# Four graph layers on one core: indirect element writes in pairs that both land before the next pair

**Profile.** How to read it: one execution, slowest core, us unless ns; L and a number is a source line. 1 busy time by engine, 2 the same in 40 slices (tenths; PEclk the granted TensorE clock), 3 DMA queues, 4 the chain that set the end, 5 groups by cost and what they waited for, 6 DMA issues and landing times.

```text
span 6568.8 us, 61396 instructions
## 1 busy us (share of the span) xinstructions
PE 3436.5 (52%) x19159; PEld 3148.7 (48%) x19160; DVE 2836.2 (43%) x3813; ACT 1676.7 (26%) x2774; POOL 2872.8 (44%) x2780
## 2 busy tenths in 40 slices
PE   0414021111113999995444444437413999959697
PEld 0314021111103899994333334326402988949697
DVE  8432000000001544456666767688921434444345
ACT  0002010000001554541000000013221645636365
POOL 1667777666664000005676777617875000020300
PEclk9957555555556999996555555569855999979898
DMA  9984020000002585853333333317302836848686
GB/s 361 343 346 128 1 63 19 19 22 18 18 15 80 180 276 189 276 177 99 88 85 87 85 88 86 86 42 215 115 19 71 276 126 206 278 131 283 196 280 196
DMA packets 589169, 931.29 MB, mean 142 GB/s; under 512 B 99379, under 2 KB 359433, under 8 KB 582550
## 3 DMA queue, kind: packets, MB, share of 16 engines
q1 hardware_dynamic: 464722, 701.52, 34.2%
q10 hardware_dynamic: 42484, 162.22, 6.2%
q0 software_dynamic: 81744, 64.83, 4.4%
HBM read 692.69 MB, written 235.58 MB: 141 GB/s over the span
## 4 chain that ended last, share of the span: by engine, by line
PE 35%; another core or an unknown queue 27%; issue 11%; DVE 11%; POOL 6%; DMA 5%; ACT 2%; ACTq 2%; DVEq 1%; SPq 0%; POOLq 0%
PE banks L904 28%; POOL cells L574 5%; DMA cells<-queue_i 4%; PE banks L827 3%; ACTq L721 2%; DVE Z L1396 1%; PE banks L986 1%; ACT wides L679 1%; DVE work L1501 1%; PE banks L958 1%; POOL work L604 1%; DVE Z L1399 1%; DVE Z L1401 1%; DVE Z L1302 1%
## 5 line engine op out<-in xcount | busy, mean ns | idle before, releaser
L904 PE MATMUL banks<-wides,rows 128*128 128x384 f32 (+2 forms) x11040 | 2157.4, 356 | 1701.7 <-issue 1155.3
L904 PEld LDWEIGHTS banks<-wides,rows 128*128 128x128 f32 x11040 | 2007.7, 196 | 1847.0 <-issue 1383.9
L1263 DVE CAST wides<-big 128x768 fp32r<-128x768 f16 (+3 forms) x1429 | 813.0, 570 | 2768.7 <-remote 1340.4
L604 POOL DMA_INDIRECT work<-tab,stage x832 | 889.8, 1069 | 1284.8 <-ACT stage L757 1030.9
L679 ACT CAST wides<-big 128x768 fp32r<-128x768 f16 (+2 forms) x1037 | 832.0, 804 | 2087.7 <-remote 1118.2
L574 POOL DMA_INDIRECT cells_b<-queue_i x784 | 814.0, 1038 | 313.3 <-issue 309.9
L574 POOL DMA_INDIRECT cells<-queue_i x784 | 800.2, 1021 | 322.0 <-issue 236.6
L958 PE MATMUL banks<-V,work 128*128 x1664 | 362.0, 405 | 443.1 <-ACT work L759 340.1
L631 POOL DMA_INDIRECT V<-tab,nodei x100 | 97.5, 975 | 1094.5 <-DMA tab<-X 770.9
L958 PEld LDWEIGHTS banks<-V,work 128*128 128x128 f32 x1664 | 335.0, 308 | 480.6 <-issue 480.6
L677 ACT ACTIVATE wides<-big 128x768 fp32r<-128x768 f16 (+1 forms) x392 | 342.5, 874 | 315.1 <-PE banks L904 180.1
(11 more groups left out here) (313 smaller groups left out, 3084.8 us busy)
## 6 DMA issues: line engine op xcount, KB each, us to landing
big<-cells SPq DMA_DIRECT2D x490, 416.0 KB
big<-cells SPq DMA_DIRECT2D x441, 384.0 KB
big<-cells_b SPq DMA_DIRECT2D x300, 384.0 KB
cells_b<-work ACTq DMA_DIRECT2D x50, 1600.0 KB
gathered<-work SPq DMA_DIRECT2D x104, 512.0 KB
work<-gathered SPq DMA_DIRECT2D x104, 512.0 KB, 4.9
big<-cells_b SPq DMA_DIRECT2D x100, 416.0 KB
cells<-work ACTq DMA_DIRECT2D x98, 416.0 KB, 15.2
```

Source lines behind the costliest of these rows:

```text
L604: pool.indirect_dma_start(msg[:, j, u, :], None, tab[0][:, :], bass.IndirectOffsetOnAxis(ap=stage[:, j * U + u:j * U + u + 1].bitcast(U32) ...
L904: last = pe.matmul(banks[:, 4 * (w % 2) + j, 0:(z - a) * P], rows2[:, s, part * D:(part + 1) * D], wides[:, q % QUEUE, (a - start) * P:(z ...
L1263: dve.tensor_copy(wides[:, (2 * m + 1) % QUEUE, 0:(z - a) * P], halves[:, m % HALVES, a * P:z * P]).then_inc(s_wided, 1)
```

**Old kernel.**

- median of 3 runs: 6574.68 us (6566.03 to 6575.9)
- the profiled execution, its time / its span: 6570.6 us / 6568.8 us
- mean granted TensorE clock: 0.74
- TensorE busy (matmul): 3436.5 us (52%)
- VectorE busy: 2836.2 us (43%)
- ScalarE busy: 1676.7 us (26%)
- GpSimd busy: 2872.8 us (44%)
- writes into `cells`, L574: x784, 800.2 us busy, mean 1021 ns, starts 132.4 to 1285.8 us
- writes into `cells_b`, L574: x784, 814.0 us busy, mean 1038 ns, starts 1291.0 to 5034.5 us

**Reference program.**

```python
edge_index = stack([src, dst])
x = layernorm(x + L0(x, edge_index))               # GCN, three layers: out[dst] += norm * (h @ W)[src]
x = layernorm(x + L1(x, edge_index, edge_weight))  # attention, softmax over each node's incoming edges
x = layernorm(x + L2(x, edge_index))               # SAGE, two layers: mean over incoming edges
x = layernorm(x + L3(x, edge_index))               # mean over outgoing edges, two layers
```

**Patch.**

`AHEAD` is the number of semaphores over which the writes are dealt in turn. Before, write `n` waited for the landing of write `n - 4`. With the change, there are two semaphores, and before each even write GpSimd waits for both, so for all writes so far. The fetch of the next piece's record is issued ahead of a piece's third write, not its fifth. The waits of other engines on all writes go over two semaphores.

```diff
-AHEAD = 4
+AHEAD = 2
...
                     for u in range(PIECE):
                         n = b * PIECE + u
-                        if n >= AHEAD:
-                            pool.wait_ge(s_scat[k][n % AHEAD], 16 * (n // AHEAD))
+                        if n and n % AHEAD == 0:
+                            for r in range(AHEAD):
+                                pool.wait_ge(s_scat[k][r], 16 * (n // AHEAD))
                         if u == AHEAD:
                             if b and k == 0:
                                 pool.sem_inc(s_written, 1)
```

**Forecast.** GpSimd's paired writes ahead of the gathers, with the product still crawling beside them, were taken to bound the kernel: 6,575 + 1,050 - 40 + 185 - 10 = 7,760 us, taken as 7,700, range 7,150 to 7,880 us.

**After the run.** New time over old: 1.0345, so slower.

The changed kernel takes 6798.99 us (median of 8 runs, 6790.83 to 6805.31), the kernel before 6572.05 us beside it: ratio 1.0345, 95% interval 1.0334 to 1.0357, so 227 us slower. The prediction gave 7,700 us (range 7,150 to 7,880); the other side that it weighed was 6,500 us.

What follows compares the result with a forecast made beforehand.

Steps and rivals of the forecast that it cites:

- the other side: Writes ahead of the gathers: pauses lift the crawl, 900 us of product hide, total about 6,500 us; chance of faster 0.12.
- The pace of the pairs: GpSimd's writes ahead of the gathers: 4.2 us per pair against 2.55, slower overall; chance of slower 0.86.
- the crowded start: GpSimd's writes until about 480 us: one landing takes 7.35 us, so 8.6 us per pair; some 81 writes out by then.
- The step that failed: Matrix product beside the writes: strips still crawl, so longer writing hides only some 28 more, worth 40 us.
- The prediction's sum: Whole kernel: 6,575 + 1,050 - 40 + 185 - 10 = 7,760 us, taken as 7,700.
- The end of the writes: Writes ahead of the gathers: they end near 3,130 us, not 2,079, adding 1,050 us.
- The same step again behind the gathers: Last 224 writes, behind the gathers: add 185 us where TensorE is busy 36 of 266 us, less 10.

**Why the prediction was wrong.**

**The main cause.** Waiting for both writes of a pair slows GpSimd's 1,344 writes ahead of the attention's gathers from mostly 1.27 to 2.08 us each in calm, and more under load. The last of them starts at 3,463 us in place of 2,080, and the gathers, which GpSimd issues behind them, start 472 us later. With pairs on these writes alone the kernel took 7017 us, 7.3% over the kernel before. The same gaps in GpSimd's issuing end a slow pace of the other engines (the crawl), which gives 245 us back behind the gathers: with pairs on the last 224 writes alone the kernel took 6283 us, 3.75% under. The difference of the two is 3.56%, where the whole change measured 3.45%, the 227 us.

**The pace of the pairs was right, and with it the direction.** That the writes ahead of the gathers would make the kernel slower was forecast and came. 4.2 us per pair was forecast in calm, 4.15 us was measured. In the crowded start 8.6 us was forecast; 8.9 to 9.2 us were measured (the chain's waits for successive pairs begin at 257.22, 266.45 and 275.30 us). By 480 us 83 writes were out, where 81 were forecast.

**The step that failed.** In the kernel before, while GpSimd writes, a strip of the matrix product takes 22.4 us. The prediction's sum kept this crawl beside the pairs, and so let the longer writing hide only 40 us of product: "If strips still crawl, the longer stretch hides only some 28 more of them, worth 40 us at the quick pace." They did not crawl. In the changed kernel TensorE was busy for 751 of the 805 us from 2,095 to 2,900 us, with GpSimd writing all the while, and TensorE had nothing left to do ahead of the gathers from 2,887 us on, 578 us before the first of them. In the kernel before, about 900 us of products stood behind the writes. So of the 1,384 us by which the writes end later only 472 us reach the gathers, where 1,010 us were forecast. The end of the writes was mis-sized too, at 1,050 us later (3,130 us); with its true value the same sum would have given some 8,095 us, further off.

**The same step again behind the gathers.** 185 us more, less 10, was forecast for the last 224 writes. The stretch from the last gather to the first quick product became 245 us shorter, since the products of layer 2 no longer wait out the writes at 22.4 us per strip but run beside them (TensorE is busy for 380 of the 388 us from 5,272 us on, with GpSimd writing until 5,817 us), and the writes themselves are needed only by layer 3.

**What the case for the other side lacked.** The rival was named with the right mechanism, "the pauses lift it", and given 0.12 for its side. It priced the end at 6,500 us, from writes that end near 3,130 us. They ended at 3,465 us: with quick products beside them the writes went at 2.90 us each (278 in 805 us), not 2.1, which is some 220 of the 335 us; the rest lies in shorter stretches of product before (23 writes from 785 to 860 us are 3.2 us apart) and isn't divided further. 335 us more, one to one into the start of the gathers, make 6,835 us of the 6,500, near the measured 6,799. The cure for the crawl slows the writes: their pace beside quick products is not that of calm. That a delay of the last write goes one to one was shown by moving 56 writes behind the gathers: 113 us earlier.

**What the rows would have told.** The crawl was read as a price of writing, which longer writing would prolong. But one row spoke against that. The kernel before has a stretch with quick products while GpSimd writes. Its window from 540 to 615 us and, for the crawl, one from 1,300 to 1,500 us (length; busy us of TensorE, its weight loads, VectorE, ScalarE and GpSimd; granted clock, DMA share, GB/s), and three of GpSimd's writes in the first:

```profile
540.00:615.00 75.00, 69.94 (x359) 65.82 (x360) 36.20 (x54) 39.23 (x47) 59.06 (x51) 0.94 0.87 280
...
1300.00:1500.00 200.00, 31.59 (x72) 20.64 (x72) 5.95 (x9) 7.48 (x9) 139.66 (x144) 0.50 0.09 20
...
577.95 1.01 POOL L574 DMA_INDIRECT cells<-queue_i  x1 [0.30 <-issue]
579.27 1.22 POOL L574 DMA_INDIRECT cells<-queue_i  x1 [0.30 <-issue]
580.79 1.21 POOL L574 DMA_INDIRECT cells<-queue_i  x1 [0.30 <-issue]
```

Writing and quick products can go together, so writing as such wasn't the price. GpSimd idles 0.30 us between the writes there, as in the crawl; what differs is that each takes longer to issue beside the strips, so that they are 1.53 us apart on average and not 1.27. TensorE had also just come out of a wait of 162 us, so this stretch alone doesn't say what frees it.

**What the crawl looks like.** ScalarE's timeline of the kernel before, in a stretch where GpSimd issues its last writes:

```profile
4813.75 0.40 ACT L649 ACTIVATE X<-Z,stat 128x128 f32<-128x128 f32 x1 [1.20 <-issue]
4815.16 0.20 ACT L649 ACTIVATION_READ_ACCUMULATOR X<-Z,stat 128x1 f32 x1 [1.01 <-issue]
4816.57 0.40 ACT L649 ACTIVATE X<-Z,stat 128x128 f32<-128x128 f32 x1 [1.22 <-issue]
4817.97 0.20 ACT L649 ACTIVATION_READ_ACCUMULATOR X<-Z,stat 128x1 f32 x1 [1.00 <-issue]
```

Instructions that need no wait start 1.40 us apart here (a few others in the stretch 0.7 us); a little earlier, the same two followed each other within 0.3 us. So these don't wait for data. TensorE's records look different. A strip has 8 matrix multiplications and 8 weight loads, in two groups, and each group runs in a burst, with a hole behind it:

```profile
1302.07 1.65 PE L904 MATMUL banks<-wides,rows 128*128 128x384 f32 x4 [9.52 <-issue]
1313.18 1.86 PE L904 MATMUL banks<-wides,rows 128*128 128x512 f32 x4 [9.47 <-issue]
```

The groups are 11.2 us apart, and 8 x 1.40 us are 11.2 us; two groups make the 22.4 us, the distance of two strips in that kernel's chain. The signal that a group's last product raises comes 8.6 us after its recorded end (median of 78 groups from 1,000 to 1,900 us) and 0.01 us after it in the quick stretch from 2,300 to 2,800 us; the casts of ScalarE and VectorE wait for this signal, and TensorE's next group for a cast. So in the product stretch it is TensorE that is slow, and the other two wait for it. That TensorE, too, gets one instruction per 1.40 us fits these numbers, but it is worked out, not shown by a run.

The Trainium skill has a rule that bears on this, in "Runtime: NRT & Kernel Launch", section "Instruction fetch mechanics": each engine streams its instructions through a transfer queue of its own, in blocks of 256 instructions, and this is mostly hidden. By that, a disturbed instruction stream would be a place to look. The trace speaks against it for the pace itself. The instruction queues of the kernel before, from 880 to 2,095 us (packets, MB, share of the DMA engines' time):

```profile
q8 instruction: 4, 0.07, 0.0%
q14 instruction: 10, 0.08, 0.0%
```

From 1,025 to 1,165 us the trace lists not one instruction packet, and the strips go by 22.4 us apart all the same, so they aren't spaced by the wait for one. Which resource the issuing of indirect writes takes from the others stays open. Something that only VectorE and GpSimd share is no explanation, as ScalarE and TensorE crawl too.

**What to carry to other kernels.**

Where an engine shows idle time that the profile can't name while GpSimd issues indirect transfers, look at the distance of plain instructions that wait for nothing; if it is the same for all of them and goes with the writes, the stage may pay for how densely GpSimd issues, and a gap there can be worth more than it costs. Price such a gap on both sides of the meeting point: it delays what waits for the last transfer and frees what runs beside it, and only the later of the two counts. Here the best of the runs were those that keep the gaps short: two under way without pairs (6147 us, one run) and four followed by a wait for all (6157 us, ratio 0.943), both well under the kernel before, while pairs overshoot.

The attention's gathers were left as they are in every run, and they may pay too. In the kernel before GpSimd issues them 1.25 us apart with 0.30 us between them, and a copy of ScalarE that waits for TensorE starts at 3145.93 us after an idle time of 21.5 us, 11 us behind the recorded end of the products. That stretch is some 1,260 us long in both kernels; what gaps in it would do is untested.

**What the runs showed of the hardware that was not expected.**

- With indirect writes of 128 elements issued mostly every 1.27 us (1.29 to 1.39 us on average over the stretches of crawl), ScalarE fell to one instruction per 1.40 us and TensorE to a group of 8 instructions per 11.2 us. With longer distances TensorE was busy for 93 to 98% of its time beside the writes: in those windows 2.2 us per write (groups of four, then a wait for all), 2.9 us (pairs) and 2.4 us (three small fills by GpSimd behind each write); in calm these kernels write every 1.7, 2.1 and 2.1 us. In groups of four, three of four distances are still 1.27 us, so a gap behind every fourth write is enough. Whether gaps count or the average distance, these runs don't separate.
- The crawl comes and goes with a delay. In the kernel before, a whole sweep of 49 strips, 784 instructions on TensorE, runs quickly from 545 to 621 us, with the writes 1.53 us apart; the next sweep, from 845 us, starts with writes 1.44 us apart, runs some 180 instructions quickly in 18 us, and is at 22.4 us per strip after some 55 us. The crawl ended about 15 us after the last write (2,080 to 2,094 us). Whether the distance of the writes decided between the two sweeps no run here tested.
- The number of writes under way doesn't decide. With two under way the same kernel crawled where no strips were read (338 writes in 475 us, 1.34 us apart on average) and ran quickly where strips delayed the landings (198 in 400 us, 2.03 us apart).
- TensorE's granted clock was 0.50 in the crawl (1.2 GHz) and 0.97 to 1.00 (2.4 GHz) in the quick stretches. It isn't what makes the crawl: TensorE was busy for only 32 of 200 us at 0.50, so a quicker clock had little to shorten.
